# A sparse graph-attention layer on one core: products and all later stages placed one slot earlier

## The diff under test

The entries of `AFTER` from "product" on are each lowered by one. The products of tile t and everything behind them thus stand one slot earlier in every engine's order, and the program has one slot less. The stages "pack", "find" and "gather" and the places of the list operations are unchanged.

```diff
-AFTER = {"pack": 1, "find": 1, "gather": 6, "product": 7, "dot": 8, "exp": 8, "mask": 9, "spread": 10, "sum": 11,
-         "total": 11, "square": 12, "moments": 12, "var": 13, "shift": 14, "out": 15}
+AFTER = {"pack": 1, "find": 1, "gather": 6, "product": 6, "dot": 7, "exp": 7, "mask": 8, "spread": 9, "sum": 10, "total": 10, "square": 11, "moments": 11, "var": 12, "shift": 13, "out": 14}
```

## What the kernel has to compute

```python
def ref(x, adj, W):                    # x (4096, 256) f32, adj (4096, 4096) int32, about 2 ones in a row
    Wh = x @ W.T
    norms = norm(Wh, axis=1, keepdims=True)
    sim = Wh @ Wh.T / (norms * norms.T + 1e-8)
    mask = (adj > 0) | eye(4096)
    alpha = softmax(where(mask, sim, -inf), axis=1)
    return layernorm(x + alpha @ Wh, axis=-1)
```

## Baseline

| | before |
|---|---|
| median of three runs | 257.73 us (256.1 to 258.56) |
| profiled execution: its time, its span | 258.46 us, 256.7 us |
| VectorE (DVE) busy | 181.3 us (71%) |
| ScalarE (ACT) busy | 176.5 us (69%) |
| TensorE (PE) busy | 198.7 us (77%) |
| GpSimd (POOL) busy | 133.0 us (52%) |
| GpSimd, gathers / `Oc` for 14 tiles | 104.8 us / 12.6 us |
| DMA rate in the 40 slices from 26 to 199 us | mostly 400 to 440 GB/s, engines 9 tenths busy or more |
| DMA rate from 205 us on | 63 to 131 GB/s |
| chain that ended last | DMA 50% (`adjb` loads 40%, gathers 11%), DVE 15%, issue 11%, PE 10% |

### One profiled run, no edit

How to read it: one execution, slowest core, us unless ns; L and a number is a source line. 1 busy time by engine, 2 the same in 40 slices (tenths; PEclk the granted TensorE clock), 3 DMA queues, 4 the chain that set the end, 5 groups by cost and what they waited for, 6 DMA issues and landing times.

```text
span 256.7 us, 4391 instructions
## 1 busy us (share of the span) xinstructions
PE 198.7 (77%) x1140; PEld 161.3 (63%) x1140; DVE 181.3 (71%) x850; ACT 176.5 (69%) x358; POOL 133.0 (52%) x159
## 2 busy tenths in 40 slices
PE   0999994539857987996998886967677799589970
PEld 0888883438646766785687674755565577377750
DVE  5345453293388558967996895689559969979981
ACT  1367988555765959497969877777777777427682
POOL 7910001002873778388858867770785078777100
PEclk9999999795995997999799999899999889979996
DMA  6999999999999999999999999999999633334313
GB/s 268 428 443 391 416 436 420 429 440 424 419 418 403 414 416 406 411 424 403 412 408 423 417 417 413 419 418 410 420 409 417 276 131 97 100 90 114 89 63 107
DMA packets 15291, 88.94 MB, mean 346 GB/s; under 512 B 3315, under 2 KB 7555, under 8 KB 10144
## 3 DMA queue, kind: packets, MB, share of 16 engines
q1 hardware_dynamic: 9936, 75.76, 71.6%
q0 software_dynamic: 5184, 12.86, 14.0%
q10 hardware_dynamic: 144, 0.02, 0.0%
HBM read 84.26 MB, written 8.42 MB: 361 GB/s over the span
## 4 chain that ended last, share of the span: by engine, by line
DMA 50%; DVE 15%; issue 11%; PE 10%; ACT 6%; POOL 5%; SPq 1%; POOLq 0%; ACTq 0%; DVEq 0%
DMA adjb<-in_adj 40%; DMA G<-wh_rows,J 11%; PE pack_ps L481 5%; POOL G L411 5%; ACT mask L563 4%; DVE junk L820 3%; PE out_ps L458 1%; PE info_bank L445 1%; DVE info L688 1%; DVE X L860 1%; DVE R L775 1%; DVE st L864 1%; DVE Oc L851 1%; PE out_ps L460 1%; PE out_ps L456 1%
## 5 line engine op out<-in xcount | busy, mean ns | idle before, releaser
L411 POOL DMA_INDIRECT G<-wh_rows,J x96 | 104.8, 1092 | 29.6 <-issue 27.3
L563 ACT ACTIVATE mask<-adjb,neg_half 128x1536 bf16<-128x1536 int32 x64 | 97.4, 1566 | 28.2 <-DMA adjb<-in_adj 28.2
L481 PE MATMUL pack_ps<-mask,bit_w 128*128 128x256 bf16 x512 | 71.2, 300 | 30.1 <-ACT mask L563 20.8
L481 PEld LDWEIGHTS pack_ps<-mask,bit_w 128*128 128x128 bf16 x512 | 52.8, 107 | 46.6 <-ACT mask L563 27.2
L427 PE MATMUL out_ps<-WT,X 128*128 128x256 f32 x128 | 29.6, 394 | 6.3 <-DMA X<-in_turned_x 6.3
L458 PE MATMUL out_ps<-G,dg 128*128 128x257 f32 x128 | 33.6, 386 | 0.0
L688 DVE MAX8 info<-pack_ps 128x8 f32<-128x128 f32 x64 | 15.8, 288 | 24.2 <-PE pack_ps L483 24.1
L820 DVE CUSTOM_DVE_ANT_0 junk<-G,Wh 128x256 f32<-128x256 f32 x64 | 25.6, 418 | 9.3 <-DMA G<-wh_rows,J 9.2
L427 PEld LDWEIGHTS out_ps<-WT,X 128*128 128x128 f32 x128 | 24.8, 198 | 10.4 <-issue 6.3
L458 PEld LDWEIGHTS out_ps<-G,dg 128*128 128x128 f32 x128 | 24.9, 195 | 3.7
L660 DVE COPY Wh<-out_ps 128x256 f32<-128x256 f32 x32 | 13.6, 424 | 16.2 <-PE out_ps L427 16.2
(11 more groups left out here) (103 smaller groups left out, 295.2 us busy)
## 6 DMA issues: line engine op xcount, KB each, us to landing
adjb<-in_adj SPq DMA_DIRECT2D x32, 2048.0 KB, 20.4
wh_rows<-Wh POOLq DMA_DIRECT2D x4, 1032.0 KB, 13.8
X<-in_turned_x SPq DMA_DIRECT2D x4, 1024.0 KB, 8.0
out<-X SPq DMA_DIRECT2D x32, 128.0 KB
G<-wh_rows,J POOLq DMA_INDIRECT x96, 7.5
WT<-in_turned_w SPq DMA_DIRECT2D x1, 256.0 KB, 2.8
adj_d<-in_adj_own ACTq DMA_DIRECT2D x1, 16.0 KB, 3.0
```

The source lines that it names most:

```text
L411: pool.indirect_dma_start(out=G[:, g, c, :], out_offset=None, in_=wh_rows, in_offset=bass.IndirectOffsetOnAxis(ap=J[:, t, c:c + 1].bitcast ...
L481: pe.matmul(pack_ps[t % 2][:, 0:WORDS], bit_w[:, q, :], mask[:, t % 2, q * WORDS:q * WORDS + WORDS], start=q == 0, stop=False)
L563: part = act.activation(mask[:, t % 2, lo:lo + QA // 2], adjb[:, t % NA, lo:lo + QA // 2], ACT.Sign, bias=neg_half[:, 0:1])
```

## A guess before measuring

It took DMA to bound the stream, then GpSimd's gathers and the last tile's work the drain. Of about 18 us lag, 8 us left, less 1.5 in the drain, gave 264 us, 256 to 273 us in 8 of 10 cases.

## Timing with the edit

The kernel now needs 9.3% more time.

The changed kernel takes 281.42 us (median of 4 runs, 280.96 to 286.37) against 257.48 us before (4 runs, 256.1 to 258.56): a ratio of 1.0927, 95% interval 1.0859 to 1.0995. It is 24 us slower. An execution more than 1.5% above the fastest of its kernel is left out of the ratios and comparisons, here the one of 286.37 us and, in the last experiment, three of four.

What follows compares the result with a forecast made beforehand.

Steps and rivals of the forecast that it cites:

- a loop over GpSimd: On GpSimd, below tile 14: odd tile's gather stands behind spread of tile t-3; 15.4 us against 12.4, about 18 us lag.
- The kernel is bound by DMA in the stream: While the adjacency streams in: 2.6 MB per tile at 420 GB/s, 6.2 us, so 12.4 us for two tiles.
- Later tiles, free of the loop: In the stream after the loop: these tiles make up perhaps half the lag, leaving 8 us at the stream's end.
- The wait that was named in passing: In later tiles, free of the loop: the first product in each batch waits too; no size given.
- The four adjacency buffers: In the stream: four buffers, 19.3 us deep, hide most of the lag on VectorE and ScalarE from the DMA.
- the rival to the other side: In the stream: landings shorten, lag is made up before the last tile, only the drain's gain stays; 256 us, no separate chance.
- The drain wins 1.5 us: After the stream: every later stage loses one slot but the last gather keeps its place; about 1.5 us won.

Runs made afterwards that it cites:

- the last experiment: The changed kernel with only each batch's first tile exempted from its landing wait, which moves one slot later; 280.81 us in the one comparable execution.

## Review

### Why the prediction was wrong

The measured outcome has one main cause. With the products one slot behind their gathers, VectorE, which works in order, stands at a product until the gather has landed. Behind that product in its order stand the steps that make the next batch's list of indices, and without the list the next gathers can't be issued. The landing thereby became part of a closed turn from list to list. From the list of tiles 8 to 11 to that of tiles 12 to 15 the changed kernel took 28.2 us: 9.4 us until the last gather of tile 9 was issued, 8.6 us until its product, 10.2 us of VectorE's work until the next list. The kernel before, which the adjacency's DMA bound, took 22.4 to 25.6 us for four tiles. With VectorE's waits for landings taken out, and every instruction and gather left, the changed kernel took 255.5 us instead of 281.4; the kernel before, with the same edit, took 257.9 instead of 257.5. Other work behind the product is late in the same way, such as the variances that ScalarE waits for ahead of its next mask.

The forecast was right that the kernel would be slower, but by a mechanism that gave only a part: it priced a loop over GpSimd and expected 264 us.

Point by point:

- *The kernel is bound by DMA in the stream, 12.4 us for two tiles, before the change.* This held: lists came every 22.4 to 25.6 us for four tiles, and without VectorE's waits for landings the kernel before kept its time.
- *A loop over GpSimd is the price: the gather of an odd tile behind the spread of the tile three before it, 15.4 us for two tiles below 14, about 18 us of lag.* The loop exists, and by itself it came out near the 8 us that were forecast: with GpSimd's order alone put as in the changed kernel, and products two slots behind, the kernel took 265.1 us, 7.6 more than before. Its turn was sized too long, as four tiles took 26.9 to 27.0 us there in place of twice 15.4, and the lag reached 12.1 us in place of 18. But it was not the cause of the 24 us. With GpSimd's order put back in the changed kernel it took 281.2 us: nothing less. The turn over tile 9's landing stayed as it was (27.75 us in place of 28.2).
- *Later tiles, free of the loop, make up half of the lag, although their first product in each batch waits too; 8 us are left at the end of the stream.* This is the step that failed, and with it the size. The wait that was named in passing and given no cost was the main term: with GpSimd's order of before, products one slot behind their gathers lost the whole 24 us by themselves. Between the lists of the batches that start with tiles 16, 20 and 24 the changed kernel needed 26.6 and 27.4 us, longer than the 24.9 and 25.6 us of before, so the lag grew from 20.9 to 24.3 us where it was forecast to shrink. These tiles are free of the loop. The lag does shrink where products stand two slots behind: from 12.1 to 8.4 us between tiles 20 and 24.
- *The four adjacency buffers hide most of the lag from the DMA.* They could not, as the slowness was not a delay that passes but a longer turn that repeats: loads landed in 10.6 us instead of 19.3, and the rate fell to 247 to 382 GB/s in most slices from 112 us on.
- *Landings shorten as the stream loosens, and the lag is made up* (the rival to the other side). They did shorten, from 9.5 to 7.5 us between 84 and 130 us, but the lag was not made up.
- *The drain wins 1.5 us.* About right: from the last gather's issue to the end it took 17.4 us instead of 19.3, and without landings the change is 2.4 us faster.

The profile of before showed the condition for all this. A product that stood two slots behind its gather already waited in 7 places, up to 3.1 us, and a slot took about 6 us. Tile 9's product came 11.2 us after its last gather was issued, and only 3.4 us of VectorE's work stood between it and the next list; one slot sooner it has some 6 us less room, and after the change 10.2 us of work stood behind it. And GpSimd's rows give no hint of it: the third gather of tile 8 is an instruction of 1.00 us whose data, in the run with GpSimd's order put back, landed 7.3 us after its start. The Trainium skill, page "Perfetto Trace Analysis", section "DMA Instruction — SWDGE (GPSIMD)", says that the profiler's end of such an instruction is when the descriptors have been generated, not when the data has moved; this trace agrees that the data comes later, with 1.00 against 7.3 us.

What stays open is how the 24 us divide between the landings of the first and the second tile of a batch. The second tile's closed the turn from the list of tiles 8 to 11; between the lists of the batches that start with tiles 16 and 20 the last landing that VectorE waited for was that of tile 16, the first of its batch, 14.2 us ahead of the next list. With the first tiles' waits put one slot later the kernel took 280.8 us in the one execution that can be compared, and no run exempted the second tiles. Nor do the two effects add: the loop costs 7.6 us alone and nothing visible beside the near products.

### What to carry to other kernels

Before a consumer is moved closer to the transfer it reads, follow the work that stands behind it on its in-order engine: if that work leads back to the issue of a later transfer, the landing time enters a closed turn, and where the turn is longer than the beat of what binds now, the difference is paid in every turn, not once. Add up that turn from the profile before and compare it with that beat; buffers ahead of the engine hide a single delay, not a slower beat. Where several waits close turns of about the same length, undoing one of them can show nothing, so remove all of them at once to see the cause, and add each alone to the kernel before to see whether it suffices. A chain of waits from the profile names one path; where the last engine on it waits for another, read that other's timeline.

### What the runs showed of the hardware

A gather's landing time went with what else was in flight, and not simply with the DMA rate. The last gather of the changed kernel, in the drain at about 100 GB/s, landed in 2.87 us by the chain of waits:

```profile
262.39 2.87 DMA G<-wh_rows,J
```

Beside the adjacency, from 84 to 130 us, the median was 9.5 us in the kernel before (411 GB/s), 12.0 us in the changed kernel without waits for landings (411 GB/s), 7.1 us with GpSimd's order alone changed (409 GB/s) and 7.5 us in the changed kernel (374 GB/s). It went roughly with the time that an adjacency load itself needed to land, 19.3, 21.1, 13.6 and 10.6 us in the same four, so with how many loads were queued. From 90 to 190 us the medians lie closer, 7.7, 7.8, 6.9 and 7.3 us.

The Trainium skill, page "DMA: Bandwidth & Descriptors", section "Queues, rings and completion order", says that each DMA engine takes turns between the queues it has work for, a packet at a time. The landing times go with that as far as 2.87 us in the drain stands against 7.1 to 12.0 us beside the adjacency; no run here shows the turns themselves, and why the time grows with the loads queued stays open.
